# Two products of zeros in the light steps of a fused attention and expert kernel

**Profiler page.** The page is one execution under the profiler, slowest core; times in us unless marked ns, Lnnn a source line. Parts: engine busy times, 40 slices in busy tenths (PEclk is TensorE's granted clock), DMA queues, the critical chain, the costliest instruction groups (busy, mean ns, idle before and its releaser), DMA issues. The chain is left out here.

```text
span 1681.8 us, 28390 instructions
## 1 busy us (share of the span) xinstructions
PE 1519.1 (90%) x10148; PEld 516.9 (31%) x10148; DVE 1150.8 (68%) x2727; ACT 1066.5 (63%) x1681; POOL 443.4 (26%) x940
## 2 busy tenths in 40 slices
PE   3799998999999999899899998899999998999395
PEld 2222223323221111232133333333333332344263
DVE  3856868677776666998797766789988897800110
ACT  1254656656465556867589855578888875888054
POOL 5400003301310000023053133123514133134538
PEclk8655759877575556997699979999999996999698
DMA  5310011111010000001101010001010100000000
GB/s 148 87 51 15 17 29 26 43 27 31 14 43 13 13 9 16 18 21 52 26 15 53 14 29 22 15 6 35 14 51 22 29 12 13 5 4 11 20 1 13
DMA packets 49244, 45.54 MB, mean 27 GB/s; under 512 B 19216, under 2 KB 33488, under 8 KB 49104
## 3 DMA queue, kind: packets, MB, share of 16 engines
q1 hardware_dynamic: 46272, 42.34, 9.5%
q10 hardware_dynamic: 2832, 1.40, 0.3%
HBM read 23.38 MB, written 20.19 MB: 26 GB/s over the span
## 5 line engine op out<-in xcount | busy, mean ns | idle before, releaser
L719 DVE TENSOR_REDUCE mx<-PS 128x1 f32<-128x512 f32 x1280 | 807.2, 683 | 199.7 <-PE PS L521 193.2
L914 ACT ACTIVATE PR<-PS 128x1024 f32<-128x1024 f32 (+3 forms) x648 | 595.8, 936 | 273.7 <-PE PS L537 143.1
L561 PE MATMUL PS<-PR,vsb 128*32 128x512 f32 (+3 forms) x3584 | 539.3, 680 | 0.0
L521 PE MATMUL PS<-K,Q 24*128 24x512 f16 (+3 forms) x1792 | 473.3, 427 | 48.9 <-DVE mx L719 26.1
L537 PE MATMUL PS<-Q,K 27*128 27x512 f16 (+3 forms) x1792 | 360.2, 420 | 33.9 <-DVE mx L719 11.4
L716 DVE CUSTOM_DVE_ANT_0 masked<-PS,causal 128x384 bf16<-128x384 f32 (+3 forms) x512 | 226.1, 487 | 93.2 <-PE PS L521 91.4
L521 PEld LDWEIGHTS PS<-K,Q 24*128 24x128 f16 x1792 | 108.4, 94 | 589.4 <-issue 218.3
L916 ACT ACTIVATE PR<-PS 128x512 f32<-128x512 f32 (+3 forms) x248 | 137.3, 554 | 144.6 <-PE PS L537 91.9
L1099 POOL TENSOR_TENSOR acc<-acc,ys 128x256 f32<-128x256 f32 x128 | 92.1, 728 | 287.4 <-ACT ys L991 232.7
L1028 POOL TENSOR_SCALAR nm<-nm 128x32 f32<-128x32 f32 x32 | 7.1, 221 | 554.3 <-DVE nm L723 554.3
L658 PE MATMUL PS<-w,hT 128*128 128x128 f32 x1024 | 147.1, 288 | 0.6
(11 more groups left out here) (121 smaller groups left out, 940.6 us busy)
## 6 DMA issues: line engine op xcount, KB each, us to landing
q_st<-part SPq DMA_DIRECT2D x24, 256.0 KB, 3.0
Q<-q_st SPq DMA_DIRECT2D x128, 48.0 KB
K<-k_st SPq DMA_DIRECT2D x124, 48.0 KB
k_st<-part SPq DMA_DIRECT2D x21, 256.0 KB, 3.9
o_st<-OS SPq DMA_DIRECT2D x256, 18.0 KB
oT<-o_st SPq DMA_DIRECT2D x8, 512.0 KB, 4.5
X<-in_L_attn_x_dram SPq DMA_DIRECT2D x4, 512.0 KB, 8.5
Q<-m_st SPq DMA_DIRECT2D x128, 6.0 KB
```

Source lines behind the costliest of these rows:

```text
L521: nc.tensor.matmul(bank[:, 0:width], q[rows, qt * P:(qt + 1) * P], k[rows, half * CH:half * CH + width], start=True, stop=True).then_inc(v ...
L561: ins = nc.tensor.matmul(PS[32 * h:32 * h + 32, AC, o:CH], vsb[j % VRING][:, kt, 9 * head:9 * head + 32], PR[t % PRING][:, h, o:CH], start ...
L719: V.tensor_reduce(top, bank[:, 0:width], AX.X, ALU.max, negate=True).then_inc(vector_taken, 1)
L914: A.activation(to[:, 2 * g:2 * g + 2, o:CH], PS[:, lo:hi + 1, o:CH], ACT.Exp).then_inc(scalar_taken, 1)
```

**Old kernel.**

| What | Value |
|---|---|
| median of 3 runs | 1680.75 us (1669.93 to 1685.87) |
| the profiled execution | 1683.84 us, span 1681.8 us |
| busy: TensorE (PE) | 1519.1 us, 90% |
| busy: VectorE (DVE) | 1150.8 us, 68% |
| busy: ScalarE (ACT) | 1066.5 us, 63% |
| busy: GpSimd (POOL) | 443.4 us, 26% |
| mean granted clock of TensorE | 0.811 of full speed |

**Task.**

```python
x = x + _layernorm(attn(_layernorm(x)))   # causal attention, 16 query heads, 4 key heads, head size 8
x = x + _layernorm(ffn(_layernorm(x)))    # full attention with 16 heads, then 8 experts
# attn / the attention in ffn, for each batch and head:
attn_logits = jnp.einsum('bghnd,bmhd->bghnm', q / scale, k)      # 1024 x 1024
attn_logits = jnp.where(causal, attn_logits, NEG_INF)            # first block only
out = jnp.einsum('bghnm,bmhd->bghnd', softmax(attn_logits), v)
# experts: top-2 gates, but every expert is computed for every token
h = relu(jnp.einsum('nd,edf->enf', xf, W1) + b1[:, None, :])
y = jnp.einsum('enf,efd->end', h, W2) + b2[:, None, :]
out = jnp.einsum('ne,end->nd', w, y)
```

**Change tried.** In the steps 2 to 425 whose side pieces are all light ones, and whose step before does not begin a new sum of values, two products are added between the side pieces and the second pair of scores. Their operands are a tile of zeros in bf16, 128 x 128 against 128 x 512, and they add into the open sum in bank `AC`, which they leave as it is. The model that chooses the banks counts 0.43 us of TensorE for them, so banks of later products can differ.

```diff
+def light(t):
+    return all(piece[2] not in MAKING or MAKING[piece[2]] < 0.5 for piece in side(t))
+
+def filled(t):
+    if not 2 <= t < LAST - LEAD or not light(t):
+        return False
+    u, s = AT[t - 1]
+    return STEPS[ORDER[u][0]][s][1] != 0
...
             banks.work("vector", 2.3 if len(piece_) == 3 else 1.2)
+    if filled(t_):
+        banks.work("PE", 0.43)
...
-        ones = sb("ones", [P, 1])
+        ones, zeros = sb("ones", [P, 1]), sb("zeros", [P, CH], BF16)
...
+            def add_zeros():
+                for _ in range(2):
+                    nc.tensor.matmul(PS[:, AC, :], zeros[:, 0:P], zeros[:, :], start=False, stop=False,
+                                     skip_group_check=True)
...
                         outputs(piece)
                         experts(piece)
+                if filled(t):
+                    add_zeros()
                 if -1 <= t < LAST - 1:
                     scores(t + 1, 0)
...
             G.memset(ones[:, :], 1.0)
+            G.memset(zeros[:, :], 0.0)
```

**Forecast.** From 100 to 1000 us it took TensorE at its lower clock as the bound; two thirds of a 117 us ceiling, 78 us, less 10 us for pairs, took 1681 to about 1612 us, range 1565 to 1665.

**After the run.** The kernel now needs 6.1% less time.

| What | Before | With the change |
|---|---|---|
| median | 1681.76 us (1669.93 to 1685.87, 4 runs) | 1576.6 us (1567.3 to 1583.83, 4 runs) |
| ratio to before | | 0.9393 (95% interval 0.9326 to 0.946) |
| the profiled execution, its span | 1683.84 us, 1681.8 us | 1567.3 us, 1565.5 us |
| mean granted clock of TensorE | 0.811 | 0.938 |

The account below looks back on a forecast made before the run.

Parts of the forecast that it names:

- Direction and price setter: Light steps, 100 to 1000 us: TensorE-bound at half clock, losing 1.2 us (32%), VectorE-paced at full clock; faster chance 0.85.
- Why the clock would rise: Half-clock filled steps: the pair eats the 0.35 us gap, TensorE runs unbroken, as before full clock at 662 us.
- How far the clock would rise: From 100 to 1000 us: clock holds through most light steps, giving two thirds of the 117 us ceiling, 78 us.
- What time at half clock costs: 468 us at 1.2 GHz: narrower steps gain less than 32%, so 25%, a ceiling of 117 us.
- What the pairs cost: Full-clock steps where TensorE was not waiting: pairs, put at 0.5 us each, take 10 us off the gain.
- The sum: Whole kernel: 78 us gained less 10 us for pairs, so 1681 - 68 = about 1612 us.
- The other side: Clock does not rise; some 110 half-clock steps pay 0.55 us each, 60 us, for 1741 us; slower chance 0.09.

**Why the prediction was right, and where it was not.**

The main cause of the measured outcome is TensorE's clock. The kernel spent about 468 of the 900 us from 100 to 1000 us at 1.2 GHz (mean granted clock 0.74); with two products of zeros in 170 light steps it spent about 72 (0.96), and took 1576.6 us in place of 1681.76. That the products did it and not the new choice of banks is shown from both sides: the new banks without the products took 1719.81 us beside 1683.65, and the products with the old banks 1569.99 beside 1672.9. What it is about these products that lifts the clock is only in part shown.

- **Direction and price setter: right.** The prediction said that the light steps were bound by TensorE at half clock, lost 1.2 us each, and would run at VectorE's pace once the clock rose. Light steps of whole width (all products of 512 columns) went from 3.78 to 2.48 us, and VectorE was busy 20.00 of 20 us there. The prediction's 2.58 us for the full-clock step was a mean of two, one of which also held the transpose of a unit's maxima; the other took 2.48 us, so the loss is 1.3 us, 34%. The time, 1576.6, lies in the range of 1565 to 1665 us, nearer its lower end than the 1612 of the likeliest case.
- **Why the clock would rise: wrong.** The prediction let the pair eat the gap of 0.35 us in which TensorE waited, so that it ran without a break, and took a rise of the clock after 2.00 us of unbroken work for the proof. Two products of 24 rows in the same place closed the same gap; TensorE showed as busy 10.00 of 10 us, the clock stayed at 0.50, and the kernel took 1782.66 us beside 1683.65 (1745.87 in its fastest run). Ordinary half-clock steps of the kernel before also have 2.00 us busy out of 2.00, with no rise behind them: one example of what came ahead of a rise was taken for its cause. That the products had 128 rows was no part of the argument, so on this point the lift was luck. What differs between the run with 24 rows and the change is how much of the array a product uses, 24 rows or 128, and with it that a product of 24 rows runs beside others while one of 128 rows runs alone; which of these it is stays open. The Trainium skill, in "TensorE: Matmul & The Clock Gate", section "What's actually happening", says that half rate is the default state, that activity releases it, and that the monitor goes by how busy TensorE has been. The first part agrees with the change (0.74 to 0.96); if busy is read as the profile's busy time, the run with 24 rows contradicts it, and the measurement decides.
- **How far the clock would rise: too low.** The prediction gave two thirds of the time at half clock. Over the same 447 steps it fell from 520 to 81 us, by 84%.
- **What time at half clock costs: too low.** The prediction's step was that narrower steps gain less than 32%, so 25% on the mean. Six narrow steps took 22.03 us at half clock and, in the same trace of the kernel before, 13.59 us at full clock: 38% less, more than the whole-width steps. The latter meet VectorE's pace; in those six VectorE was busy only 11.68 of the 13.59 us and TensorE throughout. The kernel before had both stretches, so this could have been read ahead.
- **What the pairs cost: too low.** The prediction took off 10 us. In narrow steps at full clock a product cost 0.22 us and none of it hid, a pair 0.45 us; the 79 filled steps before step 112 took 197.6 us with one product, 210.8 with two and 238.9 with four. That is 13 us for the second product and 28 for a second pair, so about 26 us for the first pair (an estimate, if the first product costs what the second does). In whole-width steps two cost no more than one (2.48 us both).
- **The sum.** All the steps together gave 114 us in the traces. With the 26 us of the pairs put back, that is 140 us for 439 us less at half clock, or 32% of them (an estimate, as the 26 are). The prediction's 117 x 2/3 - 10 = 68 counted too little clock and too little gain from it, and its 10 us were too little as well; the last error took back a part of the first two. Its remark that the last 330 us hold no filled step was off too: the last one ended 258 us before the end.
- **The other side: its condition did not come, and its price was a mean that fitted no step.** It put a pair in a half-clock step at 0.9 us and took off the gap of 0.35, 0.55 us net. Where a pair in every fourth step failed to lift the clock, a narrow step, in which TensorE had no such gap, paid 0.96 us for it (5.00 us in place of 4.04), and a whole-width step 0.14 (3.93 in place of 3.79). With products that don't lift the clock at all, the 24-row ones, the kernel was indeed slower, by 99 us in the median and by 62 in its fastest run; the new banks alone cost 36 of the 99.

**What to carry to other kernels.**

Read the granted clock by stretch before pricing anything on TensorE: a stretch that is 90% busy at half clock can be a problem of the clock and not of the work, and products that do nothing but fill the array can pay for themselves several times over there (here about 140 us gained for 26 paid, an estimate). Find the price of a lift by comparing steps of the same shape at both clocks in the same trace, and ask for each shape which engine sets its pace at full clock, since that decides both what the lift gives and whether a filler hides. Try fillers that use the whole array: here a filler that only closed the gaps lifted nothing. And fill with as little as lifts: one product of 512 columns on all rows was at least as good as two (1559.69 us, ratio 0.9273 with 0.9209 to 0.9336, against 0.9393 with 0.9326 to 0.946), while a pair in every fourth step left the first 120 us of the stretch at 0.56 in its profiled execution.

**What the runs showed of the hardware that was not expected.**

- TensorE can show as busy for 10.00 of 10 us, step after step, and be granted half its clock: products of 24 and 27 rows, and of 128 rows by 32 columns, did not lift it by themselves in a run of some forty light steps, even with no break between them. They are not always too little: the same kinds of products stood alone ahead of the rise at 663 us in the kernel before, when two rounds of values came 2.76 us apart and not 3.79. One product of 128 rows by 128 columns and 512 columns of zeros in each filled step lifted it from 0.74 to 0.95, so operands of zeros do not stand in the way.
- The clock makes a kernel's time depend on things that don't change its work: other banks for the same products moved the mean clock of 100 to 1000 us from 0.74 to 0.68 and the median by 2%.
